# Low parts two products later, and three down projections in the next batch: a fused attention and expert block

### What is the reference?

```python
shared = silu(x @ sg_w.T) * (x @ su_w.T) @ sd_w.T
scores = sigmoid(x @ gate_w.T) + gate_bias
# 4 of 8 groups by their best score, then 6 of 64 experts, weights normalised -> comb
h = silu(einsum('th,eih->eti', x, eg_w)) * einsum('th,eih->eti', x, eu_w)
routed = einsum('eti,ehi,te->th', h, ed_w, comb)
out = layernorm(x + shared + routed)
```

### What does the change do?

VectorE computes hid_lo of the unit two before the one whose product it has just made (LO_LAG = 2), where it was one before; at the start of a batch it makes the last two hid_lo of the batch before. TensorE's down projection is three units behind in all steps: the last three of a batch stand in steps 0, 1 and 2 of the next (before: the last two in steps 0 and 1, and two together in step 32). The residual that opens a batch's sum in y_ps moves from step 2 to step 3, ScalarE's copy of y_ps from step 1 to step 2, and VectorE's add_bias_0 from before the hid_lo of step 1 to behind it.

```diff
--- before.py
+++ after.py
@@ -56,6 +56,7 @@
     LAG = 3
     R = 3
     SPARE = (0, 18)
+    LO_LAG = 2
 
 
     ctx = ExitStack()
@@ -262,7 +263,7 @@
         PE_FIRST_AT = dict(
             PE_AT, turn_weights=(2, AMID), kv_proj_0=(2, AMID), q_proj=(3, BEHIND))
         ACT_AT = dict(
-            split_x=(0, AHEAD), take_weights=(1, AMID), take_y=(1, BEHIND),
+            split_x=(0, AHEAD), take_weights=(1, AMID), take_y=(2, BEHIND),
             square_kv_0=(2, BEHIND), square_kv_1=(3, BEHIND), split_q=(4, AMID),
             split_kn_0=(10, BEHIND), split_kn_1=(11, BEHIND), square_y=(15, AMID),
             split_kvm=(14, BEHIND), split_att=(16, BEHIND), gelu=(18, AMID), take_cen=(22, AHEAD),
@@ -271,7 +272,7 @@
         POOL_AT = dict(
             rest_kn=(10, BEHIND))
         DVE_AT = dict(
-            rest_x=(1, AHEAD), add_bias_0=(1, AMID), add_bias_1=(3, AHEAD),
+            rest_x=(1, AHEAD), add_bias_0=(1, BEHIND), add_bias_1=(3, AHEAD),
             sum_squares_0=(3, BEHIND), sum_squares_1=(4, BEHIND), normalise_kv_0=(8, BEHIND),
             normalise_kv_1=(10, AMID), rest_kn=(11, BEHIND), rest_q=(12, AHEAD),
             scale_ktv=(13, BEHIND), add_ktv=(13, BEHIND), rest_kvm=(14, AMID), add_x=(16, AMID),
@@ -520,14 +521,12 @@
 
                     if first and step == LAG:
                         pe.wait_ge(s_wlo, len(PIECES))
+                    if step == LAG:
+                        residual(b, side)
                     if step >= LAG:
                         down(b, step - LAG)
-                    elif step < 2 and not first:
-                        down(b - 1, step + NS - 2)
-                    if step == NS - 1:
-                        down(b, NS - LAG)
-                    if step == 2:
-                        residual(b, side)
+                    elif not first:
+                        down(b - 1, NS + step - LAG)
                     between(b, side, first, last, (step, BEHIND))
 
             pe.wait_ge(s_ones, 1)
@@ -566,7 +565,7 @@
                 batch(b, 1, False, False)
                 batch(b + 1, 0, False, False)
             batch(NB - 1, 1, False, True)
-            for step in range(NS - 2, NS):
+            for step in range(NS - LAG, NS):
                 down(NB - 1, step)
             turn_y(NB - 1)
 
@@ -1173,10 +1172,10 @@
                     if last and step == NS - 1:
                         scale_last(b, step)
                     between(b, side, first, last, (step, AMID))
-                    if step >= 1:
-                        hidden_lo(b, step - 1)
+                    if step >= LO_LAG:
+                        hidden_lo(b, step - LO_LAG)
                     elif not first:
-                        hidden_lo(b - 1, NS - 1)
+                        hidden_lo(b - 1, NS + step - LO_LAG)
                     between(b, side, first, last, (step, BEHIND))
 
             setup = [0]
@@ -1285,7 +1284,8 @@
                 batch(b, 1, False, False)
                 batch(b + 1, 0, False, False)
             batch(NB - 1, 1, False, True)
-            hidden_lo(NB - 1, NS - 1)
+            for step in range(NS - LO_LAG, NS):
+                hidden_lo(NB - 1, step)
             dve.wait_ge(s["zsq"], NB)
             rsqrt(2 * NB + 1, LN2, [(LN2, C)], 0, NEWTON - 1)
```

### What does the profiler show before the change?

The page is one execution under the profiler, slowest core; times in us unless marked ns, Lnnn a source line. Parts: engine busy times, 40 slices in busy tenths (PEclk is TensorE's granted clock), DMA queues, the critical chain, the costliest instruction groups (busy, mean ns, idle before and its releaser), DMA issues.

```text
span 776.5 us, 11479 instructions
## 1 busy us (share of the span) xinstructions
PE 691.7 (89%) x3049; PEld 538.9 (69%) x3049; DVE 647.6 (83%) x1253; ACT 426.9 (55%) x867; POOL 424.8 (55%) x287
## 2 busy tenths in 40 slices
PE   7669989897998889988998989978899979989994
PEld 6557667685776667766776767756677757768873
DVE  6888987979888997879888897879978898787675
ACT  4334457554774447554664548545475546655653
POOL 4535556546555465545555556534655455656662
PEclk8988999999999999999999999999999999999998
DMA  6320000000000000000000000100000000000000
GB/s 221 104 73 1 0 15 0 1 1 1 1 12 18 0 1 1 27 2 0 1 0 28 0 0 1 27 3 0 0 0 27 1 0 1 0 15 0 1 9 20
DMA packets 7159, 11.90 MB, mean 15 GB/s; under 512 B 576, under 2 KB 4672, under 8 KB 7104
## 3 DMA queue, kind: packets, MB, share of 16 engines
q1 hardware_dynamic: 6816, 11.04, 4.4%
q10 hardware_dynamic: 288, 0.30, 0.2%
HBM read 9.25 MB, written 2.10 MB: 15 GB/s over the span
## 4 chain that ended last, share of the span: by engine, by line
issue 57%; POOL 22%; DVE 8%; PE 8%; ACT 2%; POOLq 1%; DMA 1%; DVEq 0%; SPq 0%; ACTq 0%
POOL work L799 21%; POOL kn L803 1%; DVE tmp L945 1%; ACT hid_hi L591 1%; DVE work L886 1%; DMA xt<-x_t_in 1%; PE y_ps L324 1%; POOLq L795 1%; PE gate_ps L326 1%; PE gate_ps L325 1%; PE gate_ps L324 1%; PE up_ps L324 1%; DVE var L937 1%; PE up_ps L326 1%; PE up_ps L325 1%
## 5 line engine op out<-in xcount | busy, mean ns | idle before, releaser
L799 POOL TENSOR_TENSOR work<-work,comb 128x512 f32<-128x512 f32 x255 | 379.8, 1500 | 303.4 <-DVE work L886 277.3
L900 DVE TENSOR_TENSOR hid_lo<-work,hid_hi 128x512 fp32r<-128x512 f32 x264 | 258.0, 977 | 65.0 <-ACT hid_hi L591 63.8
L591 ACT CAST hid_hi<-work 128x512 fp32r<-128x512 f32 x264 | 164.0, 621 | 223.5 <-POOL work L799 216.5
L886 DVE TENSOR_TENSOR work<-work,up_ps 128x512 f32<-128x512 f32 x248 | 168.7, 680 | 20.7 <-PE up_ps L326 7.5
L582 ACT ACTIVATE work<-gate_ps 128x512 f32<-128x512 f32 x248 | 148.0, 597 | 40.5 <-PE gate_ps L326 39.9
L324 PE MATMUL y_ps<-hid_hi,moe_hi 128*128 128x512 f32 x264 | 110.6, 419 | 48.2 <-ACT hid_hi L591 33.4
L324 PEld LDWEIGHTS y_ps<-hid_hi,moe_hi 128*128 128x128 f32 x264 | 49.6, 188 | 83.8 <-ACT hid_hi L591 63.0
L326 PE MATMUL y_ps<-hid_hi,moe_lo 128*128 128x512 f32 x264 | 104.7, 397 | 0.0
L325 PE MATMUL y_ps<-hid_lo,moe_hi 128*128 128x512 f32 x264 | 103.6, 392 | 0.0
L324 PE MATMUL up_ps<-xn_hi,moe_hi 128*128 128x512 f32 x248 | 99.3, 401 | 1.2 <-DVE work L886 1.0
L324 PE MATMUL gate_ps<-xn_hi,moe_hi 128*128 128x512 f32 x248 | 98.6, 398 | 0.0
(11 more groups left out here) (179 smaller groups left out, 894.4 us busy)
## 6 DMA issues: line engine op xcount, KB each, us to landing
work<-moe_w_in SPq DMA_DIRECT2D x9, 704.0 KB, 4.1
xt<-x_t_in SPq DMA_DIRECT2D x8, 256.0 KB, 2.7
out<-z_out SPq DMA_DIRECT2D x8, 256.0 KB, 2.3
shared<-proj_in SPq DMA_DIRECT2D x1, 352.0 KB, 3.0
row<-rows_in ACTq DMA_DIRECT2D x1, 288.0 KB, 5.7
col<-cols_in ACTq DMA_DIRECT2D x1, 7.0 KB, 3.2
```

What stands on the lines that cost most here:

```text
L591: act.copy(hid_hi[step % R][:, :], hid[step % R]).then_inc(s_hhi, 1)
L799: pool.tensor_tensor(hid[step % R], prod[step % R], comb[:, :], ALU.mult).then_inc(s_scaled, 1)
L886: dve.tensor_tensor((hid if step == 0 else prod)[step % R], silu[step % R], banks(side, step)[1][:, :], ALU.mult).then_inc(s_prod, 1)
L900: dve.tensor_tensor(hid_lo[step % R][:, :], hid[step % R], hid_hi[step % R][:, :], ALU.subtract).then_inc(s_hlo, 1)
```

### How fast was the old version?

| | |
|---|---|
| time, median of 3 | 785.05 us (784.27 to 785.97) |
| the profiled execution | 778.24 us, span 776.5 us |
| granted TensorE clock, mean | 0.979 |
| TensorE (PE) busy | 691.7 us, 89% |
| VectorE (DVE) busy | 647.6 us, 83% |
| ScalarE (ACT) busy | 426.9 us, 55% |
| GpSimd (POOL) busy | 424.8 us, 55% |
| product on VectorE (L886) | 248 of one form, mean 680 ns |
| scaling on GpSimd (L799) | 255, mean 1500 ns |
| hid_hi on ScalarE (L591) | 264, mean 621 ns |
| hid_lo on VectorE (L900) | 264, mean 977 ns |
| one unit of 9 matmuls, TensorE waiting for nothing | 2.07 us (first gate matmul at 439.86 us, that of the next unit at 441.93) |

### What did the forecast say?

TensorE (busy 691.7 of 776.5 us) and VectorE (647.6) were taken to bound the kernel. Waits for hid_lo rising 14.6 to 50 and for hid_hi falling 96 to 50 netted 10 us or less off TensorE's idle time: likeliest 777 us, range 764 to 791.

### Did it help?

New time over old: 1.0124, so slower.

The changed kernel takes 794.82 us (793.28 to 795.33, 4 runs) against 784.66 before, a ratio of 1.0124 with a 95% interval of 1.0104 to 1.0144: slower by 10 us, where 777 us was forecast. The profiled execution took 795.28 us, with a span of 793.6 and a mean granted TensorE clock of 0.978 (0.979 before). That of the kernel before, 778.24 us, was a fast one of its runs, so the profiled spans lie 17 us apart where the medians lie 10.

What follows compares the result with a forecast made beforehand.

Steps and rivals of the forecast that it cites:

- TensorE's idle time is mostly a wait for hid_hi, and sooner products shrink it from 96 to 50 us: At TensorE's down projection: earlier products, scalings and casts cut waits for hid_hi from 96 to perhaps 50 us.
- About 95 us of VectorE are freed: On VectorE: 63.8 us of waits for hid_hi go, plus an estimated 31 us from 71 subtractions each losing 0.44 us.
- Some 2 us of play shrink to about half a us: Between hid_lo's end and its down projection: less slack, so waits for hid_lo grow from 14.6 to perhaps 50 us.
- The rival named beside the forecast: Lost play costs 1.6 us at two VectorE bursts a batch, 26 us against 16 won: 795 us; chance of slower 0.26.
- Two down projections back to back are parted: At the end of a batch: TensorE's two consecutive down projections are separated; no size of its own given.

### Why was the prediction wrong?

**What held the time.** The changed kernel is slower because TensorE's down projection waits for hid_lo, the low part of the hidden values, which VectorE now makes one product later than before, while TensorE still projects down three units behind. The mean time from the end of hid_lo to its down projection fell from 1.08 to 0.64 us, and the gaps before the down projections (TensorE's idle time just before them, over the whole profiled run) grew from 58 to 86 us; TensorE's gaps elsewhere fell from 16 to 1 us. The sum, +13 us, is most of the 17 us by which the two profiled spans differ. The cause was put to the test from both sides, each time against new runs of the kernel before. With the later hid_lo taken back alone the kernel took 785.9 us, 1.0035 of before; with it kept and TensorE four units behind instead of three it took 764.6 us, 0.976 of before, and the gaps fell to 24 us; with the subtraction taken ahead of the next product again, but left behind VectorE's other work of the previous step, it took 773.3 us, 0.991 of before, with gaps of 52 us.

**"TensorE's idle time is mostly a wait for hid_hi, and sooner products shrink it from 96 to 50 us": the step that failed.** The waits of the profile put 96.4 us of the down projection's idle time down to hid_hi and 14.6 us to hid_lo. By the starts in the timeline it was hid_lo each time: all 55 down projections with a gap before the change began within 0.2 us of their hid_lo's end, while their hid_hi had been ready 2.3 us before that hid_lo in the mean, and never less than 0.7 us (4.5 and 3.0 us after the change). Where the profile named hid_hi, a later unit's cast had just raised the same semaphore. It could have been known without the timeline, since hid_lo is the rest that hid_hi leaves and can't be ready first. Read so, the change postpones the very thing that TensorE waits for. In the changed kernel the profile still names hid_hi for 103.5 us.

**"About 95 us of VectorE are freed": 84 us were, and they were spent on waiting.** VectorE's waits for hid_hi went from 63.8 us to none and its low parts from 977 to 901 ns, 20 us in all where 31 had been estimated. But the idle time before its products rose by 91 us, from 20.7 to 112.1: TensorE, held up at the down projection, delivered the next gate and up later. Time freed on an engine counts only if its input is there.

**"Some 2 us of play shrink to about half a us": the right direction from a sum that was too short, and priced far too low.** The sum added only the durations of product, scaling, cast and subtraction, 3.9 us from the end of up to the end of hid_lo. Measured it was 6.8 us in the mean before and 7.8 after (5.5 "at the earliest" in the sum), since each step also waits its turn on its engine; the down projection started 7.8 and 8.4 us after the end of up. So the play was 1.1 us before, not 2, and 0.6 after. The growth of the waits was set at 35 us, to be outweighed by a fall of 46 that didn't come. In units 0 to 29 the gaps went from 33 to 74 us. They stand where VectorE has other work between a product and the subtraction behind it or before it: 1.9 us a batch at unit 4 and 1.2 at unit 8 (roots and normalising of k and v), 1.3 at unit 12 (k-v products), 1.2 at units 17 and 21 (splitting of the gelu output, roots of the layer norm). Before the change units 4, 8, 12, 17 and 21 had none; units 5, 9 and 13, whose subtractions stood in the same three steps as those of 4, 8 and 12 do now, had 1.0, 1.1 and 0.4. So part of the growth is old gaps made longer, and the ones at units 17 and 21 are new. The rival named beside the forecast, two such bursts a batch and 795 us, had the right mechanism; that it met the time is in part luck, since it counted too few bursts and left out what the changed batch's end gives back.

**"Two down projections back to back are parted": right, worth 13 us of gaps and needed.** The gaps of a batch's last three units fell from 25 to 12 us over the run. Alone, the moves took them to 6 us, but TensorE's gaps elsewhere grew from 16 to 38 us, and the kernel took 1.0035 of before. Without them, the later hid_lo took 837.3 us, 1.070 of before, with 39 us of gaps at the ends of the batches and GpSimd waiting 74.2 us for the expert weights.

**Is the idea worthless, then?** No. With TensorE four units behind, hid_lo two units after its product gave 764.6 us and one unit after it 788.9; up to 16 us of that difference may be the lower granted clock of the latter. Neither more play without the freed VectorE nor the reverse paid here. Without more play, a smaller step paid 0.9%: the subtraction one product behind, with VectorE's other work of the step ahead of it.

**What stays open.** Why the moves alone cost 0.35%, whether four units of lag gain more with the subtraction placed ahead of the product, and why the granted clock differs between kernels that do the same matmuls (mean 0.949 to 0.979 in the profiled runs) were not tested.

### What carries over to other kernels?

Where an instruction waits for several results, find the last one by its end in the timeline and by the data's order, not by the name in the list of waits: a result made from another can't be ready before it, and a semaphore that a later round has raised again can be named in its place. Before work is made later to spare an engine a wait, read the play of whoever reads it off the trace (a sum of durations gave twice the measured one here), and set it beside the bursts of the engine that makes it; if the play is half a microsecond and bursts are one to two, deepen the reader's lag in the same change, or postpone the work only behind what its engine has to do anyway and not behind the next product. A later production and a later consumption are one change: the later low part without the moved down projections cost 7% here, four units of lag with the early low part cost 0.8%, and both together gained 2.4%.

### What did the runs show of the hardware?

The order in which VectorE's subtraction and GpSimd's scaling start decides who pays. In the fifth batch of the changed kernel, the subtraction that started at 449.82, 0.02 us ahead of the scaling, took 0.68 us and the scaling 1.81; the one that started at 453.16, 0.04 us behind the scaling, took 1.77 us and the scaling 1.26. Over the whole changed kernel, the 168 subtractions that a scaling joined later took 0.70 us in the mean and those scalings 1.68; the 28 that started up to 0.15 us behind a scaling took 1.78 us and those scalings 1.28. At 452.96 one small operation of VectorE between the product and the subtraction was enough to turn the order, and the subtraction took 1.1 us longer just where the play is short. The Trainium skill, "GPSIMD Engine Reference", section "Specifications", says that GpSimd's SBUF interfaces are shared with VectorE and contended by VectorE instructions with two SBUF inputs; the subtraction has two, and the trace agrees: the product, one of whose inputs is in PSUM, took 0.67 to 0.69 us in all 248 cases, 89 of them beside a scaling.
